# Layer 1's routing: batch 0's ranks counted ahead of the shared expert, its rows placed ahead of batch 1's choice

## The chip, the cores and the metric

One core of one Trainium2 chip runs the whole program. The metric is the device time of one execution in microseconds, the median of several runs; lower is better. All times below are microseconds unless marked ns, and times of day in a trace count from the start of the span.

## The reference, cut to what matters

Four layers are applied in turn to x (4 batches, 512 tokens, 256 features). The change touches the mixture of experts of layer 1 alone:

```python
x = x + L0_ffn(L0_cond(x))
x = x + L1_ffn(L1_cond(x))     # touched
x = x + L2_ffn(L2_cond(x))
x = x + L3_ffn(L3_cond(x))

def L1_ffn(x, ...):            # E = 15 experts, K = 3
    shared = relu(xt @ sW1 + sb1) @ sW2 + sb2
    probs = softmax(xt @ router_W + router_b)
    top_p, top_i = top_k(probs, K)
    cw = zeros((n, E)).at[arange(n)[:, None], top_i].set(top_p)
    h = relu(einsum('nd,edh->neh', xt, eW1) + eb1)
    ye = einsum('neh,ehd->ned', h, eW2) + eb2
    return shared + einsum('ned,ne->nd', ye, cw)
```

Every token goes to three of the 15 experts. The kernel's tables are 16 wide: column 0 stands for the shared expert, with the gate 1, and columns 1 to 15 for the routed ones.

## The kernel before, in words

Layers 0 and 1 are computed for two batches at a time: two pairs (`it` = 0 and 1), each with batches `u` = 0 and 1. Each engine has its own instruction stream, written out by hand in the order in which it is to run; nothing is scheduled by a program. An engine works strictly in its order, and it waits for the others at counting semaphores (`wait_ge`). Matrix products are made in three passes (`mm3`, lines 443, 446 and 447: high by high, low by high, high by low), so each operand has a rounded part (`_hi`) and a residue (`_lo`).

At the end of each pair layer 1's routing and shared expert run like this. On TensorE: the conditioned x of both batches (`cond1`, `cond1_rows`), the router's logits (`logits1`), and then, in this order, `shared_up(0)`, `rank(0)`, `shared_up(1)`, `rank(1)`, the shared expert's second product of both batches, and the transposed gates. `shared_up(u)` is 12 products of 512 columns. `rank(u)` (lines 989 to 1000) waits for the mask of the chosen experts (`l1_mask`) and makes 14 products of 16 columns in float32, which the trace shows as 28 matmul rows (lines 994, 996 and 999): ten count for every token how many earlier tokens of its batch chose each expert, and four sum the mask to give the batch's counts.

VectorE forms the mask: `logits_in(u)` (lines 2120 to 2126), then ScalarE's exponential (line 1565), then `choose(u)` (lines 2128 to 2155), a chain of 20 short instructions (softmax, the eight largest, their indices, the mask, the gates). `place_rows(u)` (lines 2157 to 2167) waits for `rank(u)` and turns ranks into row numbers: 12 short instructions, the first at line 2159 and the last, the cast to `idx`, at line 2166. It adds each batch's counts to `cnt`, so batch 0 comes first. Its order is `choose(0)`, `logits_in(1)`, `choose(1)`, `place_rows(0)`, the four residues of the shared expert (line 2223), `place_rows(1)`; in the first pair the splits of the next pair's x stand between. After the second pair `tile_table` (from line 2171) works out where each expert's rows end and which expert each of 38 tiles belongs to.

GpSimd scatters each token's row to the memory buffer `xs`, three times per token: 12 indirect DMAs per batch (`scatter`, line 685), 24 per pair. Those of batch `u` wait for its `idx`. The 24 of the first pair are issued four at a time between the weight splits of the second pair; the 24 of the second pair run in one go. GpSimd also makes residues of weights (`split`, lines 667 to 678): a cast to `w_hi` (line 674, or ScalarE's at line 1481) and a subtraction to `w_lo` (line 677). A split of chunk g must not begin before TensorE has begun chunk g - 2 (`w_begun`); the first product of `shared_up(0)` is such a beginning. SP loads the weights (line 507) as splits free their buffers.

After the second pair SP waits for the ends of the experts' rows (`tails_ready`), clears the rows behind them (`zero_tail`, lines 433 and 434; SP issues eight of the 15, ScalarE's queue seven), loads the weights of the first four tiles (lines 539 and 546), waits until all tails are cleared and all 48 scatters have landed (lines 551 and 552), and only then loads the first tile's rows from `xs` (line 557), which TensorE transposes (line 1040). The 38 expert tiles follow, then layers 2 and 3.

Of the kernel before, what the change touches and what calls it, by code (L numbers as in the profile page):

```python
# [117 lines left out]
def build(nc, A):  # L118
    with ExitStack() as ctx:
# [17 lines left out]
        def B(u, i):  # L137
            return bank[4 * u + i]
# [70 lines left out]
        def row(name, n):  # L209
            return rows[:, R[name]:R[name] + n]  # L210
# [229 lines left out]
        def mm3(out, sh, sl, mh, ml, first, last, begin=False):  # L440


            i = nc.tensor.matmul(out, sh, mh, start=first, stop=False)  # L443
            if begin:
                i.then_inc(w_begun.sem, 1)
            nc.tensor.matmul(out, sh, ml, start=False, stop=False)  # L446
            return nc.tensor.matmul(out, sl, mh, start=False, stop=last)  # L447
# [362 lines left out]
        def _(pe):  # L810
# [8 lines left out]
            def weights(g):  # L819
                pe.wait_ge(*w_ready(0, g + 1))  # L820
                return w_hi[g % W_SLOTS], w_lo[g % W_SLOTS]

            for it in range(PAIRS):
# [147 lines left out]
                def logits1(u):  # L971
                    pe.wait_ge(*l1c_h(it, 2 * u + 2))
                    pe.wait_ge(*rows_sb(it, 2 * u + 1))
                    for t in range(NT):
                        for k in range(KD):
                            mm = mm3(B(u, 2)[:, 16 * t:16 * t + 16], h_hi[u][:, k, tok(t)], h_lo[u][:, k, tok(t)],
                                     small_at(sm_hi, "router", k, E1), small_at(sm_lo, "router", k, E1),
                                     k == 0, k == KD - 1)
                    mm.then_inc(l1_logits.sem, 1)

                def shared_up(u):
                    for m in range(KD):
                        for k in range(KD):
                            cols = slice(D * k + P * m, D * k + P * m + P)
                            mm = mm3(B(u, m)[:], wh[:, cols], wl[:, cols], h_hi[u][:, k, :], h_lo[u][:, k, :],
                                     k == 0, k == KD - 1, begin=u == 0 and m == 0 and k == 0)
                    mm.then_inc(sh_up.sem, 1)

                def rank(u):
                    pe.wait_ge(*l1_mask(it, u + 1))  # L990
                    pe.wait_ge(*rows_sb(it, 2 * u + 2))
                    for t in range(NT):
                        out = B(u, 3)[:, 16 * t:16 * t + 16]
                        nc.tensor.matmul(out, earlier, mk[u][:, t, :], start=True, stop=t == 0)
                        for before_t in range(t):
                            nc.tensor.matmul(out, ones[:], mk[u][:, before_t, :], start=False,
                                             stop=before_t == t - 1)
                    for t in range(NT):
                        mm = nc.tensor.matmul(B(u, 3)[:, 64:80], ones[:], mk[u][:, t, :], start=t == 0,
                                              stop=t == NT - 1)  # L1000
                    mm.then_inc(rank_ready.sem, 1)
# [5 lines left out]
                cond1_rows(1)  # L1007
                logits1(1)
                wh, wl = weights(g0 + C_SHARED)
                shared_up(0)  # L1010
                rank(0)
                shared_up(1)
                rank(1)
                for u in U:
# [860 lines left out]
        def _(dve):  # L1875
# [46 lines left out]
            for it in range(PAIRS):  # L1922

                def step(ins):

                    n_step[0] += 1
                    ins.then_inc(dve_step.sem, 1)
                    dve.wait_ge(*dve_step(0, n_step[0]))
# [19 lines left out]
                def bc(col, n):  # L1948
                    return col.unsqueeze(2).broadcast_to([P, NT, n])
# [170 lines left out]
                def logits_in(u):  # L2120
                    dve.wait_ge(*l1_logits(it, u + 1))
                    step(v.tensor_tensor(lg[u][:, :, RE], B(u, 2)[:, 0:64].rearrange("p (t e) -> p t e", t=NT)[:, :, RE],
                                         row("rb", E1 - 1).unsqueeze(1).broadcast_to([P, NT, E1 - 1]), ALU.add))
                    step(v.tensor_reduce(st[u][:, 0, :], lg[u][:, :, RE], AX.X, ALU.max))
                    v.tensor_tensor(lg[u][:, :, RE], lg[u][:, :, RE], bc(st[u][:, 0, :], E1 - 1),
                                    ALU.subtract).then_inc(l1_exp_in.sem, 1)

                def choose(u):
                    dve.wait_ge(*l1_exp(it, u + 1))
                    step(v.tensor_reduce(st[u][:, 1, :], pe_[u][:, :, RE], AX.X, ALU.add))  # L2130
                    step(v.reciprocal(st[u][:, 2, :], st[u][:, 1, :]))
                    step(v.tensor_tensor(pe_[u][:, :, RE], pe_[u][:, :, RE], bc(st[u][:, 2, :], E1 - 1), ALU.mult))
                    for t in range(NT):
                        last = v.max(m8[u][:, t, :], pe_[u][:, t, RE])
                        if t < NT - 1:
                            n_step[0] += 1
                            last.then_inc(dve_step.sem, 1)
                    step(last)
                    for t in range(NT):
                        last = v.max_index(i8[u][:, t, :], m8[u][:, t, :], pe_[u][:, t, RE])  # L2140
                        if t < NT - 1:
                            n_step[0] += 1
                            last.then_inc(dve_step.sem, 1)
                    step(last)
                    step(v.tensor_copy(i8f[u][:], i8[u][:]))
                    step(chosen(mk, u, 0))
                    step(chosen(fb, u, 1))
                    step(v.tensor_tensor(mk[u][:, :, RE], mk[u][:, :, RE], fb[u][:, :, RE], ALU.add))
                    step(chosen(fb, u, 2))
                    v.tensor_tensor(mk[u][:, :, RE], mk[u][:, :, RE], fb[u][:, :, RE], ALU.add).then_inc(l1_mask.sem, 1)  # L2150
                    step(v.memset(rw[u][:, :, 0:1], 1.0))
                    dve.wait_ge(*l1_mask(it, u + 1))
                    v.tensor_tensor(rw[u][:, :, RE], pe_[u][:, :, RE], mk[u][:, :, RE],
                                    ALU.mult).then_inc(l1_cw.sem, 1)
                    step(v.tensor_copy(p3[:, 2 * it + u, :, :], m8[u][:, :, 0:TOP1]))

                def place_rows(u):
                    dve.wait_ge(*rank_ready(it, u + 1))
                    step(v.tensor_tensor(lg[u][:], B(u, 3)[:, 0:64].rearrange("p (t e) -> p t e", t=NT),
                                         cnt[:].unsqueeze(1).broadcast_to([P, NT, E1]), ALU.add))  # L2160
                    step(v.tensor_tensor(cnt[:], cnt[:], B(u, 3)[:, 64:80], ALU.add))
                    for j in range(TOP1):
                        step(chosen(fb, u, j))
                        step(v.tensor_tensor(fb[u][:, :, RE], fb[u][:, :, RE], lg[u][:, :, RE], ALU.mult))
                        step(v.tensor_reduce(idxf[:, :, j], fb[u][:, :, RE], AX.X, ALU.add))
                    v.tensor_copy(idx[:, 2 * it + u, :, :], idxf[:]).then_inc(idx1.sem, 1)  # L2166
                    dve.wait_ge(*idx1(it, u + 1))
# [35 lines left out]
                for u in U:  # L2203
                    for m in range(KD):
                        dve.wait_ge(*l1c_hi(it, 2 * u + m + 1))
                        v.scalar_tensor_tensor(h_lo[u][:, m, :], B(u, m)[:], vec("l1b", m),
                                               h_hi[u][:, m, :].bitcast(F32), ALU.add,
                                               ALU.subtract).then_inc(l1c_h.sem, 1)
                    for tp in range(2):
                        dve.wait_ge(*rows_ready(it, 2 * u + tp + 1))  # L2210
                        v.tensor_tensor(hrow[u][:, 2 * tp:2 * tp + 2, :],
                                        B(u, 2 + tp)[:].rearrange("p (t d) -> p t d", t=2),
                                        row("l1b", D).unsqueeze(1).broadcast_to([P, 2, D]),
                                        ALU.add).then_inc(rows_sb.sem, 1)
                    if u == 1:
                        choose(0)
                    logits_in(u)
                choose(1)
                place_rows(0)
                for u in U:  # L2220
                    for m in range(KD):
                        dve.wait_ge(*sh_hi(it, 2 * u + m + 1))
# [695 lines left out]
```

## Time and profile before

| what | value |
|---|---|
| median of 3 runs | 1478.0 us |
| the three runs | 1477.2, 1478.0 and 1488.79 us |
| the profiled execution, its time | 1488.24 us |
| the profiled execution, its span | 1486.4 us |
| mean granted TensorE clock in it | 0.921 of full speed |
| end of the first pair, routing | about 199 to 240 us of the span |
| end of the second pair, routing | about 420 to 458 us of the span |
| the first expert tile's transposes begin | 486.43 us of the span |

The profiled execution is a single one, and it is 10.24 us over the median of the runs. 1.84 us of its time lie outside the span. A row of the timeline reads: start, duration, engine, line, operation, written tile, read tiles, shape, count, and in brackets the idle time before it with what ended it. PEclk is the TensorE clock that was granted, 1.00 for 2.4 GHz and 0.50 for 1.2 GHz; a stretch in which it changed shows a value between.

### The profile page before, as it was taken

Reading aid. Unit: us, or ns where it says so; the run is one execution under the profiler, and the core shown is the slowest. Engines: PE = TensorE matmul, PEld = TensorE weight load, DVE = VectorE, ACT = ScalarE, POOL = GpSimd, SP = SyncE. Lnnn points to the kernel's source line nnn. Section 1 sums busy time; section 2 is a strip of 40 time slices with the busy share of each in tenths; the row PEclk is TensorE's granted clock in tenths of the full one; section 3 lists DMA queues with packets and bytes.
Section 4 is the critical chain, followed back from the end, with each engine's and each line's share of the span. In section 5 each row is a group of like instructions: output and inputs, shape, how many; then the busy total and the mean of one; then the engine's idle time right before and its main releaser. Section 6 shows DMA issues by size and latency. Waiting matters only on the chain.

```text
span 1486.4 us, 18666 instructions
## 1 busy us (share of the span) xinstructions
PE 1296.6 (87%) x6536; PEld 1100.2 (74%) x6536; DVE 1018.7 (69%) x1854; ACT 566.4 (38%) x952; POOL 627.7 (42%) x339
## 2 busy tenths in 40 slices
PE   5999899999893799936888999998899998996798
PEld 4998687898692699824776788776678787874686
DVE  7499677499763555545765433478848994799987
ACT  3301413301420688713445454533443334432231
POOL 4320104720006566575000654266436543565690
PEclk9899889899996899958999999999899999998799
DMA  5400002400007789852000636412312161232000
GB/s 185 154 18 28 29 15 71 142 22 8 1 4 234 223 267 303 269 182 65 17 0 1 230 131 236 182 64 106 131 61 93 70 241 59 77 121 100 0 1 29
DMA packets 57533, 154.96 MB, mean 104 GB/s; under 512 B 6992, under 2 KB 31072, under 8 KB 57312
## 3 DMA queue, kind: packets, MB, share of 16 engines
q1 hardware_dynamic: 49600, 136.08, 27.3%
q0 software_dynamic: 4608, 12.59, 2.6%
q10 hardware_dynamic: 3232, 5.11, 1.0%
q8 instruction: 52, 0.85, 0.2%
q14 instruction: 41, 0.34, 0.1%
HBM read 120.98 MB, written 32.77 MB: 103 GB/s over the span
## 4 chain that ended last, share of the span: by engine, by line
PE 48%; DVE 22%; issue 16%; POOL 5%; ACT 4%; SPq 2%; DMA 2%; another core or an unknown queue 1%; DVEq 0%; ACTq 0%; POOLq 0%
PE bank L443 15%; PE bank L447 14%; PE bank L446 14%; DVE G L496 3%; DVE bank L2424 2%; DVE F L2448 2%; DVE acc L2448 2%; POOL VW L496 1%; PE bank L1212 1%; POOL w_lo L677 1%; DVE acc L2717 1%; POOL xs L685 1%; PE bank L1040 1%; PE bank L861 1%
## 5 line engine op out<-in xcount | busy, mean ns | idle before, releaser
L443 PE MATMUL bank<-x_hi,w_hi 128*128 128x512 f32 (+1 forms) x560 | 218.3, 390 | 30.5 <-POOL w_lo L723 7.9
L446 PE MATMUL bank<-x_lo,w_hi 128*128 128x512 f32 (+1 forms) x560 | 212.8, 380 | 0.0
L447 PE MATMUL bank<-x_hi,w_lo 128*128 128x512 f32 (+1 forms) x560 | 212.5, 379 | 0.0
L723 POOL TENSOR_TENSOR w_lo<-raw,w_hi 128x1024 fp32r<-128x1024 f32 x36 | 89.3, 2480 | 193.6 <-ACT w_hi L1693 178.8
L443 PE MATMUL bank<-hid_hi,w_hi 128*128 128x512 f32 x328 | 133.7, 408 | 30.9 <-DVE hid_lo L2379 25.7
L443 PEld LDWEIGHTS bank<-x_hi,w_hi 128*128 128x128 f32 x560 | 109.9, 196 | 56.0 <-issue 18.3
L1794 ACT ACTIVATE hid_hi<-bank 128x512 fp32r<-128x512 f32 x96 | 57.5, 599 | 217.4 <-DVE bank L2424 217.4
L446 PE MATMUL bank<-hid_lo,w_hi 128*128 128x512 f32 x328 | 131.1, 400 | 0.0
L447 PE MATMUL bank<-hid_hi,w_lo 128*128 128x512 f32 x328 | 130.9, 399 | 0.0
L447 PEld LDWEIGHTS bank<-x_hi,w_lo 128*128 128x128 f32 x560 | 109.9, 196 | 19.2
L446 PEld LDWEIGHTS bank<-x_lo,w_hi 128*128 128x128 f32 x560 | 110.0, 196 | 17.7
L2424 DVE SCALAR_TENSOR_TENSOR bank<-G,skw,bank 128x512 f32<-128x512 f32 x64 | 48.1, 751 | 99.2 <-PE bank L447 94.6
L496 POOL TENSOR_TENSOR VW<-F,VW 128x1024 f32<-128x1024 f32 x32 | 77.0, 2409 | 82.5 <-DVE G L496 79.8
L443 PEld LDWEIGHTS bank<-hid_hi,w_hi 128*128 128x128 f32 x328 | 64.0, 195 | 52.4 <-DVE hid_lo L2379 30.1
L674 POOL CAST w_hi<-raw 128x1024 fp32r<-128x1024 f32 (+1 forms) x12 | 14.2, 1182 | 192.1 <-issue 182.1
L496 POOL TENSOR_TENSOR VW<-acc,VW 128x1024 f32<-128x1024 f32 x32 | 85.7, 2700 | 13.4 <-DVE F L2717 7.8
L677 POOL TENSOR_TENSOR w_lo<-raw,w_hi 128x1024 fp32r<-128x1024 f32 (+1 forms) x30 | 79.0, 2633 | 27.8 <-ACT w_hi L1481 26.0
L1788 ACT ACTIVATE G<-bank 128x512 f32<-128x512 f32 x96 | 57.3, 597 | 76.7 <-PE bank L447 76.6
L443 PE MATMUL bank<-w_hi,h_hi 128*128 128x384 f32 (+1 forms) x224 | 80.2, 358 | 2.7 <-DVE rw L2021 2.7
L2429 DVE TENSOR_TENSOR hid_lo<-bank,hid_hi 128x512 fp32r<-128x512 f32 x96 | 65.8, 685 | 22.1 <-ACT hid_hi L1794 21.9
L446 PE MATMUL bank<-w_lo,h_hi 128*128 128x384 f32 (+1 forms) x224 | 78.9, 352 | 0.0
L685 POOL DMA_INDIRECT xs<-G,idx x48 | 47.0, 979 | 75.2 <-DVE idx L2166 59.9
(467 smaller groups left out, 3538.7 us busy)
## 6 DMA issues: line engine op xcount, KB each, us to landing
raw<-in_skill SPq DMA_DIRECT2D x32, 768.0 KB
raw<-in_l1e SPq DMA_DIRECT2D x20, 513.0 KB
base<-xs SPq DMA_DIRECT2D x38, 256.0 KB, 4.6
ys<-F SPq DMA_DIRECT2D x38, 256.0 KB, 4.9
VW<-in_l1e SPq DMA_DIRECT2D x18, 513.0 KB, 5.0
w_hi<-kept SPq DMA_DIRECT2D x12, 768.0 KB, 4.3
w_lo<-kept SPq DMA_DIRECT2D x12, 768.0 KB, 5.9
raw<-in_l0c SPq DMA_DIRECT2D x12, 512.0 KB
```

The lines of the kernel that those rows point to most:

```text
L443: i = nc.tensor.matmul(out, sh, mh, start=first, stop=False)
L446: nc.tensor.matmul(out, sh, ml, start=False, stop=False)
L447: return nc.tensor.matmul(out, sl, mh, start=False, stop=last)
L496: return eng.tensor_tensor(dst, a, b, ALU.mult)
L677: nc.gpsimd.tensor_tensor(w_lo[s][:, 0:n], raw_at(g)[0][:, 0:n], w_hi[s][:, 0:n].bitcast(F32), ALU.subtract).then_inc(w_ready.sem, 1)
L685: nc.gpsimd.indirect_dma_start(A["xs"], bass.IndirectOffsetOnAxis(ap=idx[:, 2 * it + u, t, j:j + 1], axis=0), hrow[u][:, t, :], None).then ...
L723: nc.gpsimd.tensor_tensor(lo[:, UP3], src[:, UP3], hi[:, UP3].bitcast(F32), ALU.subtract).then_inc(w_up_ready.sem, 1)
L1788: nc.scalar.activation(gelu3[g % 2], PB[g % 2][0][:], ACT.Gelu_apprx_tanh).then_inc(g3_gelu.sem, 1)
L1794: nc.scalar.activation(hid_hi[0][:, g % HID3, :], PB[g % 2][1][:], ACT.Copy).then_inc(g3_hi.sem, 1)
L2424: v.scalar_tensor_tensor(PB[g % 2][1][:], gelu3[g % 2], skw[:, b, j:j + 1] if j < 2 else 1.0, PB[g % 2][1][:], ALU.mult, ALU.mult).then_in ...
L2429: v.tensor_tensor(hid_lo[0][:, g % HID3, :], PB[g % 2][1][:], hid_hi[0][:, g % HID3, :].bitcast(F32), ALU.subtract).then_inc(g3_hid.sem, 1)
L2448: return v.tensor_reduce(dst, src, AX.X, ALU.add)
```

## The change

On TensorE `rank(0)` is issued ahead of `shared_up(0)`; on VectorE `place_rows(0)` is issued ahead of `choose(1)`. Both hold in both pairs. Nothing else is touched: no instruction is added or removed, and no wait.

```diff
@@ TensorE, in the loop over pairs @@
                 logits1(1)
                 wh, wl = weights(g0 + C_SHARED)
+                rank(0)
                 shared_up(0)
-                rank(0)
                 shared_up(1)
                 rank(1)
@@ VectorE, in the loop over pairs @@
                     if u == 1:
                         choose(0)
                     logits_in(u)
+                place_rows(0)
                 choose(1)
-                place_rows(0)
                 for u in U:
```

## Rows read from the trace of the kernel before

**Rows 1.** The page: busy time of TensorE, and the chain by engine.

```profile
PE 1296.6 (87%) x6536; PEld 1100.2 (74%) x6536; DVE 1018.7 (69%) x1854; ACT 566.4 (38%) x952; POOL 627.7 (42%) x339
...
PE 48%; DVE 22%; issue 16%; POOL 5%; ACT 4%; SPq 2%; DMA 2%; another core or an unknown queue 1%; DVEq 0%; ACTq 0%; POOLq 0%
```

**Rows 2.** Windows: stretch, length, then busy time by engine, PEclk, DMA share, GB/s.

```profile
211.00:216.50 5.50, 5.50 (x15) 4.34 (x16) 4.78 (x14) 0.26 (x2) 3.42 (x2) 0.50 0.01 3
216.50:220.00 3.50, 3.50 (x28) 3.47 (x29) 2.73 (x23) 2.24 (x4) 0.00 (x0) 0.92 0.48 150
220.00:224.30 4.30, 4.30 (x15) 3.42 (x13) 3.79 (x14) 0.00 (x0) 0.50 (x1) 0.60 0.00 0
432.80:436.90 4.10, 4.10 (x13) 3.25 (x14) 3.32 (x22) 0.25 (x1) 0.00 (x0) 0.67 0.00 0
436.90:440.00 3.10, 3.10 (x30) 3.10 (x28) 1.99 (x14) 2.24 (x4) 0.00 (x0) 1.00 0.00 0
440.00:442.80 2.80, 2.80 (x14) 2.29 (x14) 2.26 (x11) 0.00 (x0) 0.00 (x0) 1.00 0.00 0
458.00:486.40 28.40, 0.00 (x0) 0.00 (x0) 1.38 (x2) 1.26 (x2) 16.14 (x16) 0.53 0.79 255
```

**Rows 3.** Timeline of VectorE, first pair: mask of batch 0, two long steps, first placing.

```profile
211.83 0.22 DVE L2150 TENSOR_TENSOR mk<-mk,fb 128x60 f32<-128x60 f32 x1
212.16 0.88 DVE L2153 TENSOR_TENSOR rw<-pexp,mk 128x60 f32<-128x60 f32 x1
...
213.66 1.84 DVE L2125 TENSOR_TENSOR lg<-lg,st 128x60 f32<-128x60 f32 x1
...
219.95 0.23 DVE L2159 TENSOR_TENSOR lg<-bank,cnt 128x64 f32<-128x64 f32 x1 [0.40 <-PE bank L999]
```

**Rows 4.** Timeline of GpSimd, first pair: one split, first scatter, next split.

```profile
211.93 1.04 POOL L674 CAST w_hi<-raw 128x1024 fp32r<-128x1024 f32 x1 [32.78 <-issue]
213.04 2.38 POOL L677 TENSOR_TENSOR w_lo<-raw,w_hi 128x1024 fp32r<-128x1024 f32 x1
223.80 1.18 POOL L685 DMA_INDIRECT xs<-G,idx  x1 [8.37 <-DVE idx L2166]
...
244.00 2.57 POOL L677 TENSOR_TENSOR w_last<-raw,w_last 128x1024 fp32r<-128x1024 f32 x1 [15.16 <-ACT w_last L1481]
```

**Rows 5.** Timeline of VectorE, second pair: masks, placing of batch 0, expert ends.

```profile
433.75 0.22 DVE L2150 TENSOR_TENSOR mk<-mk,fb 128x60 f32<-128x60 f32 x1
...
435.45 0.22 DVE L2130 TENSOR_REDUCE st<-pexp 128x4 f32<-128x60 f32 x1 [0.32 <-ACT pexp L1565]
...
438.55 0.22 DVE L2150 TENSOR_TENSOR mk<-mk,fb 128x60 f32<-128x60 f32 x1
...
440.20 0.23 DVE L2159 TENSOR_TENSOR lg<-bank,cnt 128x64 f32<-128x64 f32 x1 [1.02 <-PE bank L999]
...
442.95 0.17 DVE L2166 CAST idx<-idxf 128x12 uint32<-128x12 f32 x1
...
449.06 0.17 DVE L2171 CAST tails<-cnt 128x15 uint32<-128x15 f32 x1
```

**Rows 6.** Timeline of GpSimd, second pair: first and last of 24 scatters.

```profile
443.91 1.01 POOL L685 DMA_INDIRECT xs<-G,idx  x1 [51.55 <-DVE idx L2166]
...
475.11 0.96 POOL L685 DMA_INDIRECT xs<-G,idx  x1 [0.30 <-issue]
```

**Rows 7.** Chain of waits, second pair: start, duration, what (SPq is SP's queue).

```profile
455.26 0.37 SPq L434
...
455.88 0.70 SPq L433
...
479.16 0.14 SPq L539
...
481.83 4.55 DMA base<-xs
```

**Rows 8.** DMA queues from 477.5 to 481: packets, MB, share (q0 carries the scatters).

```profile
DMA packets 160, 0.59 MB, mean 169 GB/s; under 512 B 16, under 2 KB 16, under 8 KB 160
...
q1 hardware_dynamic: 160, 0.59, 69.4%
```

## The prediction, made before the change was run

> **What bounds the kernel now.** I read the page first, then the windows and timelines of the two stretches in which the moved code runs, then the chain of waits between the second pair and the expert tiles. Over the whole span TensorE is busy 87% and makes up 48% of the chain [rows 1], but that average says little here. The edited lines run twice, some 25 us each time, and the two places have different limits.
>
> At the end of the first pair TensorE is never idle: from 211.0 to 224.3 it is busy in every stretch [rows 2]. A hole made in it there goes to the end. GpSimd has time: after the first four scatters, from 223.80 on, it stood idle 15.16 us before the split at 244.00, which waited for ScalarE [rows 4].
>
> At the end of the second pair the limit comes later: from 458.0 to 486.4 TensorE does nothing at all [rows 2]. It waits for the first tile's rows, which SP asks for at 481.83 and which land 4.55 later [rows 7]. Two things lead there. One is GpSimd's 24 scatters, the first at 443.91, the last from 475.11 to 476.07 [rows 6]. The other is SP's own list of tail clearings and weight loads, which begins when the experts' ends are known, at 449.06 + 0.17 = 449.23 [rows 5]. The second one ended last in this execution. From 477.5 to 481 the queue of the scatters moved nothing [rows 8], so they had landed, while SP was still issuing at 479.16 [rows 7]. SP was slow: instructions that took 0.37 at 455.26 took 0.70 from 455.88 [rows 7], up to 479.16.
>
> **The change, first pair.** Nothing is added; what changes is who waits. Moved are 14 small products past 12 large ones on TensorE, and 12 short VectorE steps past 20. The logits end at 211.0, where the first stretch of rows 2 begins. Now `rank(0)` is next, and the mask is written at 211.83 + 0.22 = 212.05 [rows 3]: a new hole of 1.05. `rank(0)` took 3.5 at PEclk 0.92 and 3.1 at 1.00; at 1.2 GHz no row shows it, and twice 3.1 is 6.2 as its upper bound [rows 2]. I take 3.8, as the clock was 0.50 from 211.0 to 216.5, after back-to-back products, and these small ones come after a pause. It ends at 215.9.
>
> `shared_up(0)` and `shared_up(1)` then run in one go. At the rows' own durations, 5.5 + 4.3, they end at 225.7; at 2.4 GHz they would need 2 x 2.8, at 1.2 GHz 2 x 5.5 [rows 2]. Meanwhile VectorE starts to place at 216.0. The 12 steps last from 440.20 to 443.12 [rows 5], 2.9. A price comes on top. What waits behind `shared_up(0)` is GpSimd's split of chunk 14, which began 0.93 after it, at 211.93 [rows 4]. It moves to about 216.8, beside the placing. Beside it two VectorE steps took 0.88 and 1.84 instead of 0.22 [rows 3, 5]: 2.3 in all, and the second ended at 215.50, just after the subtraction on GpSimd at 215.42 [rows 4]. I move these 2.3 from `choose(0)` and `logits_in(1)` to the placing, which so ends at 221.2. `choose(1)` has its mask 3.3 after its start (435.45 to 438.77 [rows 5]): 224.5. TensorE needs that mask at 225.7, so it does not wait for it.
>
> The Trainium skill, page "SBUF — State Buffer", section "Who interferes with whom", has a rule that speaks against this move: a VectorE instruction with two SBUF inputs and a GpSimd instruction that reads SBUF exclude each other for a whole instruction. The two long steps are of that kind, and the trace agrees with it (1.84 instead of 0.22). By the rule the placing would be held up to the split's end at 220.3, with some eight steps of 2.9/12 left, and the mask would come at 225.5: the sum stays, but even with the large products at 2.4 GHz the first pair would lose 1.2.
>
> So `rank(1)` starts at 225.7 instead of 224.3: **+1.4**. Bounds: with full clock everywhere TensorE waits for the mask, at best without any holding up (221.5, a gain of 2.8), with it 223.8 (a gain of 0.5); at 1.2 GHz throughout 212.05 + 6.2 + 11.0 = 229.3, a loss of 5.0. I take +1.4, from the rows of these very stretches. GpSimd's four scatters come a little earlier, at no gain, since the split behind them waits for ScalarE until 244 [rows 4]. SP's load behind the moved split starts some 4.8 later, near 220.4; GpSimd splits its chunk only after the one of 244.00 [rows 4], and without that cover of over 20 us it would cost the 4.8. ScalarE's relu of batch 0 also starts later, but its residue now stands behind `choose(1)` anyway.
>
> **The change, second pair.** Logits end at 432.8 [rows 2], the mask is there at 433.75 + 0.22 = 433.97 [rows 5]: a hole of 1.2. `rank(0)` at 3.8 ends at 437.8 (bounds 437.1 and 440.2). The placing runs from 437.9 to 440.8 instead of 440.20 to 443.12. No split runs beside it: GpSimd had been idle 51.55 us when it got its first index [rows 6]. **The scatters start 2.3 earlier** (bounds 3.0 and none); their own 32.16, from 443.91 to 476.07 [rows 6], stay, since batch 1's index comes long before the thirteenth. So they end at 473.8.
>
> The price is at the other end. `choose(1)` starts at 440.8 instead of 435.45, and its mask is ready at 444.1. TensorE ends both `shared_up` at 437.8 + 4.1 + 2.8 = 444.7 [rows 2], `rank(1)` at 447.8. The residues, 3.0 in all (443.12 to 446.1, the latter 2.9 before 449.06), fit in front of that. The second placing runs 447.9 to 450.85, and the experts' ends come at 450.9 instead of 449.06: **+1.8**. At full clock VectorE alone sets it, and its pause for `rank(0)` leaves +0.8; at 1.2 GHz it is +8 and more (third rival).
>
> SP starts 1.8 later, has the same list, and asks for the first rows at 483.6. The earlier scatters then hide behind it: they had 3 us to spare already.
>
> **Sum.** +1.4 + 1.8 = +3.2 on 1488.24 gives 1491.4 for an execution like the profiled one, which lay 10.24 above the median. On the median: 1478.0 + 3.2 = **1481.2**, 0.2% slower. About 1% is what a measurement of this kernel can tell from no change, so this counts as no change.
>
> **Rivals.**
>
> *The scatters end it (faster).* Place: SP's wait for the 48 scatters. It decides as soon as SP gets there before the last one has landed. For it: SP's slowness, from 455.88 to 479.16, stands in one execution that lay 10 us over the median; at 0.37 for each instruction these 23.3 would be 12.3, and SP would be there near 471. Against it: in this execution SP came 3 us after them [rows 7, 8], and starts 1.8 later now. Price: +1.4 - 2.3 = -0.9, **1477.1**. A weaker form: SP's slow phase ends with the scatters, 2.3 earlier, at 476.9. SP is then 1.8 + 2.3 = 4.1 behind, six slow instructions, which cost 1.5 at the fast pace (0.14 and 0.37 in rows 7): the first rows are asked for at 476.9 + 1.5 + 2.7 = 481.1, -0.7, with the first pair 1478.7.
>
> *The move misses its aim.* If `rank(0)` runs at 1.2 GHz its 6.2 eats the lead: batch 0's index comes at 443.1, as before, and the scatters start no earlier. The rest is the forecast's with 2.4 more in each pair, so **1486.0**. For it: the clock was 0.50 and 0.67 in the stretches where `rank(0)` now falls. Against it: it rose to 1.00 by 436.9, and the pause comes first.
>
> *The clock stays down (slower).* Two `shared_up` now follow each other with no small products between. If all this runs at 1.2 GHz the first pair loses 5.0, and in the second `rank(1)` ends at 440.2 + 11.0 + 3.1 = 454.3 instead of 446.1: +8.2, in all +13.2, **1491.2**. It decides where PEclk is 0.50 from the end of `rank(0)` to the start of `rank(1)`. Against it: the same 12 products took 2.8 at 1.00 in the second pair [rows 2].
>
> **How the numbers follow.** Forecast 0.45, scatters with its weaker form 0.35, missed aim 0.12, clock 0.05; 0.03 for a shift of the clock further on. All but the last two stay within 1% (1463.2 to 1492.8). The range: at the low end the full-clock bounds with the scatters last, -0.5 - 3.0, 1474.5, and 1.5 more for the clock further on: 1473. At the high end the missed aim at 1486.0, and the before's own run of 1488.79, as a median of three may fall on such a run: 1490. Faster by over 1%: 0.02, for a clock shift; slower by over 1%: 0.04, half of the clock rival and such a shift; within: 0.94.
>
> **What would show it.** Right: TensorE idle about 1 us ahead of line 994 in both pairs; in the second pair, all shifted by the first one's loss, the first scatter near 441.6 instead of 443.91; the cast of `tails` near 450.9; SP with no wait at lines 551 and 552; line 1040 of the first tile some 3 us later. Wrong: SP waiting for scatters, or its slow phase gone or moved; steps of `place_rows(0)` of over 1 us in the second pair; PEclk at 0.50 through both `shared_up`; a changed total with these stretches unchanged.

## The result and the profile after

Over 25 runs of each kernel the change takes 1494.34 us in the median and the kernel before 1485.56: the ratio is 1.0059, with a 95% interval of 1.0040 to 1.0077. The change costs 8.8 us (5.9 to 11.4), where +3.2 was forecast. The kernel before also lies higher over these runs than the 1478.0 of the three runs on which the prediction put its range; only the difference is discussed here.

The profiled execution of the changed kernel took 1489.96 us, with a span of 1488.1, that is 1.7 over that of before. What single spans hide, the stretches show. From the first step of the logits on VectorE to the next pair's first gated step the first pair took 43.93 instead of 37.93. From the same step to the first transposes of line 1040 the second pair took 64.93 instead of 60.76. That is 6.0 + 4.2; 1.1 came back ahead of the first pair, 1.3 between the two and 6.0 behind line 1040, where the unchanged rest took 994.0 to 1005.4 in the 14 profiles of this study. So a single execution says little about the whole.

The page's line of busy time already tells the kind of loss: the same 6536 products kept TensorE busy 12.2 longer than in [rows 1].

```profile
PE 1308.8 (88%) x6536; PEld 1109.4 (75%) x6536; DVE 1015.2 (68%) x1854; ACT 566.3 (38%) x952; POOL 629.3 (42%) x339
```

The windows of the changed kernel, which answer [rows 2]. The columns are stretch, length, busy time of TensorE, of its weight loads, of VectorE, ScalarE and GpSimd, then PEclk, DMA share and GB/s:

```profile
209.30:223.00 13.70, 12.56 (x46) 11.23 (x46) 7.80 (x28) 0.71 (x2) 3.46 (x2) 0.50 0.05 7
...
217.00:225.20 8.20, 8.20 (x25) 6.46 (x25) 7.31 (x30) 2.24 (x4) 4.64 (x3) 0.64 0.22 64
225.20:229.50 4.30, 3.50 (x31) 3.21 (x29) 4.07 (x12) 2.24 (x4) 2.90 (x3) 1.00 0.31 112
436.20:442.40 6.20, 6.17 (x29) 6.20 (x30) 0.97 (x6) 0.25 (x1) 0.00 (x0) 0.50 0.00 0
442.40:450.60 8.20, 8.20 (x25) 6.44 (x26) 6.91 (x38) 2.24 (x4) 3.58 (x4) 0.64 0.13 48
450.60:453.80 3.20, 3.20 (x30) 3.20 (x29) 1.47 (x3) 2.24 (x4) 0.93 (x2) 1.00 0.12 41
458.00:494.20 36.20, 8.00 (x24) 3.33 (x22) 8.15 (x18) 2.32 (x4) 18.27 (x17) 0.60 0.76 250
```

The clock stood at 0.50 for 13.7 in one piece, from the end of the logits through the pause and all of `rank(0)` into the large products. `rank(0)` fills the fourth line of the fence (436.2 to 442.4): TensorE is busy throughout, and the same 14 products that took 3.1 at 1.00 in [rows 2] take 6.2. The two `shared_up` follow in 8.3 and 8.2, in a stretch in which the clock rose (0.64), and `rank(1)` behind them runs at 1.00 in 3.2.

TensorE's timeline of the changed kernel, in both pairs:

```profile
211.07 1.00 PE L994 MATMUL bank<-mk,base 128*128 128x16 f32 x4 [1.14 <-issue]
...
226.29 0.62 PE L994 MATMUL bank<-mk,base 128*128 128x16 f32 x4 [0.80 <-issue]
237.86 5.09 PE L1030 MATMUL bank<-G,K 16*128 16x512 f32 x8 [0.24 <-ACT G L1577]
436.23 1.00 PE L994 MATMUL bank<-mk,base 128*128 128x16 f32 x4 [1.26 <-issue]
```

The pauses of 1.14 and 1.26 ahead of `rank(0)` are the forecast's 1.05 and 1.2. The 0.80 ahead of the first pair's `rank(1)` is a wait that was not forecast. With it `rank(1)` begins 16.36 after the end of the logits (226.29 against 211.07 - 1.14 = 209.93). Before it was 12.98 (224.12 against 210.78 + 0.36 = 211.14), by TensorE's timeline of the kernel before, which shows the last product of the logits in both pairs, the first row of `rank(1)`, and line 1030:

```profile
210.78 0.36 PE L447 MATMUL bank<-sm_hi,h_lo 128*128 128x16 f32 x1
...
224.12 0.51 PE L994 MATMUL bank<-mk,base 128*128 128x16 f32 x4
...
235.60 3.70 PE L1030 MATMUL bank<-G,K 16*128 16x512 f32 x8 [0.24 <-ACT G L1577]
...
432.55 0.36 PE L447 MATMUL bank<-sm_hi,h_lo 128*128 128x16 f32 x1
```

VectorE's timeline of the changed kernel, first pair:

```profile
217.24 0.23 DVE L2159 TENSOR_TENSOR lg<-bank,cnt 128x64 f32<-128x64 f32 x1 [5.09 <-PE bank L999]
...
218.46 0.69 DVE L2118 TENSOR_TENSOR fb<-rows,i8f 128x60 f32<-128x60 f32 x1
219.18 2.41 DVE L2164 TENSOR_TENSOR fb<-fb,lg 128x60 f32<-128x60 f32 x1
...
226.02 0.22 DVE L2150 TENSOR_TENSOR mk<-mk,fb 128x60 f32<-128x60 f32 x1
```

And GpSimd's, first pair:

```profile
217.97 1.10 POOL L674 CAST w_hi<-raw 128x1024 fp32r<-128x1024 f32 x1 [39.91 <-issue]
219.15 2.36 POOL L677 TENSOR_TENSOR w_lo<-raw,w_hi 128x1024 fp32r<-128x1024 f32 x1
```

The split has moved beside the placing, as forecast, and holds up two of its steps: 0.69 + 2.41 instead of 0.44, 2.66 in all. The second ends at 221.59, just after GpSimd's subtraction at 221.51. The rule of the Trainium skill that the prediction weighed ("SBUF — State Buffer", "Who interferes with whom") agrees with this too.

The second pair. VectorE's timeline, first and last step of the first placing, and the experts' ends:

```profile
442.39 0.23 DVE L2159 TENSOR_TENSOR lg<-bank,cnt 128x64 f32<-128x64 f32 x1 [5.09 <-PE bank L999]
...
445.14 0.17 DVE L2166 CAST idx<-idxf 128x12 uint32<-128x12 f32 x1
...
456.78 0.17 DVE L2171 CAST tails<-cnt 128x15 uint32<-128x15 f32 x1
```

GpSimd's timeline, first and last of the 24 scatters:

```profile
446.10 1.01 POOL L685 DMA_INDIRECT xs<-G,idx  x1 [50.08 <-DVE idx L2166]
...
477.82 0.96 POOL L685 DMA_INDIRECT xs<-G,idx  x1 [0.30 <-issue]
```

The logits end here at 436.23 - 1.26 = 434.97. The first index stands at 445.14, 10.17 later; before it was 442.95 against 432.55 + 0.36 = 432.91, 10.04 later. The first scatter starts 11.13 after the logits; before, 11.00 [rows 5, 6]. The move was to bring the scatters forward, and counted from the logits they start when they did before. The tails come 21.81 after the logits instead of 16.15.

The chain of waits of the changed kernel, second pair, answers [rows 7]:

```profile
458.07 0.70 issue
...
480.73 0.70 SPq L434
...
482.41 0.37 SPq L434
...
487.78 0.02 SPq L552
...
488.55 5.58 DMA base<-xs
```

SP again goes through its list without a stop for the scatters and asks for the first rows. From the cast of `tails` to the first transposes it takes 37.40 (before: 37.37).

### The profile page after: what moved, and what is told of

It is laid out like the page before. It is cut to its first block, busy times and chain, and to the rows that moved or that the text cites. A ratio compares the mean times of both kernels' runs of the same rounds, so it can differ in the third digit from the quotient of the medians.

```text
span 1488.1 us, 18666 instructions
## 1 busy us (share of the span) xinstructions
PE 1308.8 (88%) x6536; PEld 1109.4 (75%) x6536; DVE 1015.2 (68%) x1854; ACT 566.3 (38%) x952; POOL 629.3 (42%) x339
## 4 chain that ended last, share of the span: by engine, by line
PE 49%; DVE 22%; issue 16%; POOL 5%; ACT 4%; DMA 2%; SPq 1%; another core or an unknown queue 1%; DVEq 0%; POOLq 0%; ACTq 0%
PE bank L443 15%; PE bank L447 14%; PE bank L446 14%; DVE G L496 3%; DVE bank L2424 3%; DVE acc L2448 2%; DVE F L2448 2%; DVE acc L2717 1%; POOL VW L496 1%; PE bank L1040 1%; POOL w_lo L677 1%; POOL xs L685 1%; PE bank L1212 1%; DVE acc L2580 1%
## 5 line engine op out<-in xcount | busy, mean ns | idle before, releaser
L674 POOL CAST w_hi<-raw 128x1024 fp32r<-128x1024 f32 (+1 forms) x12 | 14.3, 1188 | 197.2 <-issue 170.0
L447 PE MATMUL bank<-w_hi,h_lo 128*128 128x384 f32 (+1 forms) x224 | 78.8, 352 | 0.0
```

## The experiments

**My theory:** the 14 products of `rank(0)`, where they now stand, run at 1.2 GHz all through, and that is the missing 2.3 in each pair; VectorE's and SP's parts are as forecast. **Its rivals:** the pause ahead of `rank(0)` makes the loss, not the products; or the two `shared_up` in a row keep the clock down; or VectorE's half, with GpSimd's split beside it, is what costs.

Microseconds for a whole kernel, below, are its ratio less one, times the median of before beside it (1485.56 to 1489.02). All stretches in this table are read from timelines, as above: from VectorE's first step of the logits to the next pair's first gated step (first pair) or to the first transposes of line 1040 (second pair); the tails are counted from the second pair's first logits step. Unchanged code scatters in it: the first pair took 35.1 to 39.2 where nothing of it was edited, the second 60.8 and 62.5. Part of this scatter lies ahead of the edited lines: from VectorE's first step to the end of the logits most profiles took 5.6 to 6.0, but four first pairs (pair1_only, split_late, thin_early, ups_first) and three second ones (before, pair0_only, ups_first) 7.1 to 7.3.

| kernel | ratio to before, 95% | first pair | its time at 0.50 | `rank(0)`, both pairs | second pair | tails | tails to line 1040 |
|---|---|---|---|---|---|---|---|
| before | | 37.93 | 13.65 | 3.59, 3.19 | 60.76 | 23.39 | 37.37 |
| the change | 1.0059 (1.0040 to 1.0077) | 43.93 | 23.89 | 6.12, 6.12 | 64.93 | 27.54 | 37.40 |
| pe_only | 1.0032 (1.0010 to 1.0055) | 39.61 | 17.07 | 6.13, 6.12 | 63.95 | 26.34 | 37.61 |
| dve_only | 1.0077 (1.0050 to 1.0104) | 44.69 | 23.89 | 3.34, 3.57 | 66.57 | 29.29 | 37.28 |
| pair0_only | 1.0051 (1.0028 to 1.0074) | 44.06 | 23.89 | 6.12, 3.19 | 62.47 | 23.42 | 39.05 |
| pair1_only | 1.0045 (1.0026 to 1.0065) | 39.23 | 16.65 | 3.61, 6.12 | 65.45 | 27.48 | 37.96 |
| fill3 | 1.0038 (1.0016 to 1.0059) | 44.21 | 23.89 | 6.16, 5.99 | 65.44 | 26.78 | 38.66 |
| hole | 1.0025 (1.0003 to 1.0047) | 42.42 | 23.75 | 3.19, 3.20 | 65.33 | 26.23 | 39.11 |
| split_late | 1.0026 (1.0005 to 1.0047) | 41.13 | 20.37 | 6.13, 6.13 | 65.79 | 27.50 | 38.29 |
| thin_early | 1.0111 (1.0077 to 1.0145) | 48.16 | 30.24 | 3.74, 3.76 | 68.97 | 31.52 | 37.45 |
| thin_late | 1.0087 (1.0059 to 1.0116) | 43.65 | 20.48 | 3.81, 5.43 | 69.24 | 31.83 | 37.42 |
| ups_first | 1.0023 (1.0000 to 1.0046) | 42.20 | 23.69 | 3.41, 3.33 | 64.48 | 26.36 | 38.12 |
| tails_first | 0.9977 (0.9949 to 1.0005) | 35.10 | 6.83 | 3.19, 3.19 | 55.84 | 19.54 | 36.30 |
| tails_first_2 | 0.9994 (0.9970 to 1.0017) | 35.14 | 6.83 | 3.19, 3.19 | 56.76 | 19.48 | 37.29 |

**Each half alone.** pe_only is the kernel before with TensorE's part of the change, dve_only with VectorE's.

```diff
 pe_only                      dve_only
+                rank(0)     +                place_rows(0)
                 shared_up(0)                 choose(1)
-                rank(0)     -                place_rows(0)
```

> Only TensorE's half of the change: rank(0) ahead of shared_up(0); VectorE keeps choose(1) ahead of place_rows(0). Theory clock: the loss of the whole change (8.8 us) comes from TensorE's pause for the mask and the thin rank(0) behind it, in which the granted clock stays at 1.2 GHz, 13.7 us long instead of 6.8 and 3.4 in the two pairs; so it is nearly all here, +6 to +9 us, with PEclk 0.50 through rank(0) and shared_up(0). Rival order: the loss comes from VectorE's order, which makes the mask of batch 1 late (GpSimd's split holds up the placing); then only the two pauses are left here, +2 to +2.5 us.

> Only VectorE's half: place_rows(0) ahead of choose(1), while TensorE keeps shared_up(0) ahead of rank(0). VectorE then waits for rank(0) before it may choose for batch 1, and TensorE waits for the mask of batch 1 ahead of rank(1): from the rows of before about 1.9 us in the first pair (mask at 226.2 instead of needed at 224.3) and 3.6 us in the second (446.4 instead of 442.8). Theory clock: these pauses and no more, +5 to +6 us, clock as before. Rival order: as much as the whole change or more, +8 to +10 us.

TensorE's half alone costs 4.8, less than my theory expected and more than its rival, and has the whole slow `rank(0)`: a window of pe_only over just these products, with full busy time at 0.50.

```profile
210.34:216.47 6.13, 6.13 (x29) 6.13 (x30) 4.26 (x29) 0.25 (x1) 0.00 (x0) 0.50 0.01 3
```

VectorE's half alone is dearer than the whole, 11.5, above both expectations: `choose(1)` then waits for a `rank(0)` that still stands behind `shared_up(0)`, and TensorE waits for its mask. TensorE's timeline of dve_only, `rank(1)` of the first pair:

```profile
223.78 0.91 PE L994 MATMUL bank<-mk,base 128*128 128x16 f32 x4 [2.04 <-DVE mk L2150]
```

Behind this wait `rank(1)` took 6.03 and in the second pair 5.21, at a mean clock of 0.51 and 0.60, which no sum had. So each half costs, and VectorE's is dear without TensorE's. That TensorE's half is cheaper alone than with VectorE's (4.8 against 8.8) is not clear of the intervals.

**Each pair alone.** The change under `if it == 0` (pair0_only) or `if it == 1` (pair1_only), the old order otherwise.

```diff
+                if it == 0:
+                    rank(0)
                 shared_up(0)
-                rank(0)
+                if not it == 0:
+                    rank(0)
```

> The whole change in the first pair alone. Theory clock: +4 to +6 us, of which the stretch from the first logits step (line 2122) to the first gated step of the next pair (line 1971), 37.9 us before and 43.9 after, shows 6. Rival order: here GpSimd's split stands beside the placing, so nearly all of the loss is here, +7 to +9, and almost none in the second pair. Forecast of the prediction: +1.4.

> The whole change in the second pair alone, where no split stands beside the placing. Theory clock: +3 to +5 us; the stretch from the second pair's first logits step (line 2122) to the first tile's transposes (line 1040) was 60.8 us before and 64.9 after. Rival order: about nothing, +0 to +1. Forecast of the prediction: +1.8.

7.6 and 6.7 us, with intervals of some 3 each way, so which pair costs more is not settled; that both cost is. Both lie above what my theory expected, and together they make 14.3 where the whole change made 8.8; the traces do not explain that (6.1 and 4.7 by the table). `rank(0)` takes 6.12 exactly where it was moved and 3.19 or 3.61 where it was not.

**Is it the pause, or the place?** fill3 is the changed kernel with the first three large products ahead of `rank(0)`, so that TensorE has work while the mask is made. hole is the kernel before with the pause alone.

```diff
 fill3                                         hole
+  shared_up(0, range(0, 1))                  +  pe.wait_ge(*l1_mask(it, 1))
   rank(0)                                       shared_up(0)
-  shared_up(0)
+  shared_up(0, range(1, 2 * KD))
```

> The whole change, but the first three of shared_up(0)'s twelve products stay ahead of rank(0), so that TensorE has 1.3 us of large products in the pause for the mask. Theory clock by the pause: with no pause the granted clock comes back to 1.00 as in before, rank(0) takes some 3.5 us instead of 6.0, and 4 to 6 us of the change's 8.8 come back. Rival, clock by the thin products: rank(0) stays at 6.0 and only the pause itself (1.1 us a pair) comes back, some 2 us. Rival order: as the change, +8 to +9 us.

> The kernel before with one wait added: TensorE waits for the mask of batch 0 ahead of shared_up(0), and nothing changes its order. Theory clock by the pause: the granted clock stays at 0.50 longer behind the pause than in before, +3 to +6 us. Rival, clock by the thin products behind the pause: only the pause itself, 1.1 us a pair, +2 to +2.5 us.

In fill3's second pair TensorE does not pause, and `rank(0)` still takes 6.0. (The whole costs 5.7, between 2.4 and 8.8, so what the spared pause gave back is not clear of noise.) The window of fill3 over `rank(0)`, second pair:

```profile
435.69:441.68 5.99, 5.99 (x30) 5.99 (x30) 0.79 (x5) 0.25 (x1) 0.00 (x0) 0.50 0.00 0
```

In its first pair a pause of 3.54 stayed: the first large product lets GpSimd's split begin, and this now holds up `choose(0)`. The window of hole over `rank(0)`, second pair, behind a pause of 1.34 and 12 large products:

```profile
441.78:444.98 3.20, 3.20 (x30) 3.20 (x29) 0.00 (x0) 2.24 (x4) 0.00 (x0) 1.00 0.00 0
```

So the pause is not what makes `rank(0)` slow; its place in front of the large products is. The pauses of 1.0 and 1.3 are not free either: the whole took 3.7 more. The interval of that, 0.4 to 7.0, takes in their own length, so that a pause costs more than itself is not shown. hole's first pair took 4.5 more, with 10.1 more at 0.50, but right behind the pause the clock stood at 0.50 for 6.8, as before; the 10.1 more lie behind 226.7 us.

**Small products without any wait.** 14 unused products of 16 columns added to the kernel before, ahead of `shared_up(0)` (thin_early) or behind it (thin_late).

```diff
+                for i in range(14):
+                    nc.tensor.matmul(B(0, 3)[:, 96:112], ones[:], ones[:, 0:16], start=True, stop=True)
                 shared_up(0)
```

> The kernel before with 14 more float32 products of 16 columns (the shape of rank(0), into an unused corner of its bank, result unused) right behind the second batch's logits, where the change puts rank(0); no wait is added. Theory, clock by thin products: behind the logits, thin themselves, the clock is at 1.2 GHz and thin products do not bring it back: the 14 take 6.0 us, not 3.1, and the clock returns only some 6 us into the large ones; per pair +5 to +6, in the second pair the tails come 5 to 6 later; +9 to +12 in all. Rival, a fixed price at the clock that is there anyway: 3.1 to 4 a pair, +6 to +8.

> The same 14 products, but behind shared_up(0), right ahead of rank(0). Theory, clock by thin products: the large ones have brought the clock back, so the 14 take 3.1 us at 1.00; +3 a pair, tails 3.1 later in the second one; +5 to +7 in all. Rival, place does not matter: the same as the early ones within 2 us.

The window of thin_early over the added products, first pair; then that of thin_late:

```profile
210.18:216.31 6.13, 6.13 (x30) 6.13 (x31) 5.05 (x34) 0.25 (x1) 0.00 (x0) 0.50 0.01 3
```

```profile
214.02:217.21 3.19, 3.19 (x31) 3.19 (x29) 2.63 (x20) 2.05 (x5) 0.19 (x1) 1.00 0.53 153
```

The same 14 products, with nothing to wait for: 6.1 behind the logits, 3.2 behind 12 large ones (3.6 in the second pair). The whole of thin_early is 16.5 us slower, where 9 to 12 were expected. In thin_late the cost came later: while `rank(0)` ran behind the added products the clock fell again (`rank(0)` took 3.81 and 5.43), and the whole is 13 us slower, about twice what was expected.

**Do two `shared_up` in a row keep the clock down?** ups_first is the kernel before with both ahead of `rank(0)` and `rank(1)`.

```diff
                 shared_up(0)
-                rank(0)
                 shared_up(1)
+                rank(0)
                 rank(1)
```

> The kernel before with both shared_up in one go and both ranks behind them; VectorE as before. Theory, clock by thin products: 24 large products in a row end the 0.50 stretch as soon as before (under 7 us long) and both ranks run at 1.00, 3.1 to 3.3 us each; batch 0 is placed later, tails 2.6 later in the second pair; +2.6 to +4 in all. Rival of the prediction, two shared_up in a row keep the clock down: 0.50 through both, 10 us and more, +8 or more.

No: in the first pair the clock was at 0.50 for 3.4 of the run of large products, and `rank(0)` behind them took 3.4. But `rank(1)`, now right behind `rank(0)`, did not stay at 1.00 as expected, so that the whole, 3.4 us, lies in the expected 2.6 to 4 by luck. Windows of ups_first over `rank(0)` and `rank(1)`, first pair:

```profile
218.54:221.95 3.41, 3.41 (x30) 3.41 (x29) 2.20 (x17) 2.99 (x6) 0.00 (x0) 0.92 0.13 54
221.79:227.92 6.13, 6.13 (x30) 6.13 (x31) 5.46 (x17) 0.00 (x0) 1.71 (x2) 0.50 0.05 17
```

**GpSimd's split out of the placing's way.** split_late is the changed kernel with the split released by the last product of `shared_up(1)`.

```diff
-   begin=u == 0 and m == 0 and k == 0)
+   begin=u == 1 and m == KD - 1 and k == KD - 1)
```

> The whole change, but GpSimd is let into its split of chunk 14 only at the last products of shared_up(1), so that nothing on GpSimd stands beside the placing of batch 0 in the first pair. Theory: the two long steps of the placing (0.69 and 2.41 us instead of 0.22) go, the mask of batch 1 comes 2.6 us earlier, TensorE's 0.80 us wait ahead of rank(1) goes; -1 us, or -4 us if that short wait is what brings the clock down again behind it. Rival: the hold-up was hidden, no change of the first pair's stretch.

VectorE's timeline of split_late, the same two steps as above:

```profile
218.30 0.22 DVE L2118 TENSOR_TENSOR fb<-rows,i8f 128x60 f32<-128x60 f32 x1
218.55 0.22 DVE L2164 TENSOR_TENSOR fb<-fb,lg 128x60 f32<-128x60 f32 x1
```

The hold-up is gone, `rank(1)` no longer waits, and the first pair takes 41.13, 2.8 less than with the change. `rank(0)` is as slow as ever. This profile is one of those with late logits: counted from their end the first pair takes 33.96, with the change 38.09, before 31.96, so 4.1 of 6.1 are back. pe_only, in which `rank(1)` does not wait either, takes 33.83. The whole of split_late costs 3.9 instead of 8.8, though the intervals overlap. So the third rival has a part in the first pair: with the split out of the placing's way two thirds of the loss there are gone, by these profiles.

**The tails earlier.** tails_first is the kernel before, with the cast of `tails` right behind the last sum of the counts, ahead of the second placing's other steps; tails_first_2 is the same once more.

```diff
                     step(v.tensor_tensor(cnt[:], cnt[:], B(u, 3)[:, 64:80], ALU.add))
+                    if it == PAIRS - 1 and u == 1:
+                        v.tensor_copy(tails[:], cnt[:, 1:E1]).then_inc(tails_ready.sem, 1)
```

> The kernel before with one cast moved: in the second pair the experts' ends (tails) are written right behind the counts, ahead of the other ten steps of batch 1's placing, 2.5 us earlier. Theory: SP's list ends the second pair, so all of it moves: -2 to -2.5 us, and line 1040's first transposes come 2.5 us earlier against the logits. Rival: the scatters end it, 0.

> The kernel before with the experts' ends written right behind the counts, once more, since the first measurement's interval (0.9949 to 1.0005) reached no change. Theory, SP's list ends the second pair: -2.5 us or a little more, ratio 0.998. Rival, the first measurement was the clock's scatter: 1.000.

The tails come 3.9 earlier and the first transposes 4.9 and 4.0 earlier, by the table. Counted from the end of the logits it is 2.5, and 3.6 and 2.6, with the scatters where they were. So SP's list ends this stretch in the kernel before, and starting it sooner pays there, but only up to the scatters: SP then gets to line 552 before they have landed and waits 6.07 and 1.5. The chain of waits of tails_first, where the last scatter ran until 471.31, then that of tails_first_2, in which the wait ends with the landing of the last scatter:

```profile
465.99 0.71 SPq L546
466.70 6.07 issue
472.77 0.02 SPq L552
```

```profile
469.73 4.28 DMA xs<-G,idx
...
474.02 0.02 SPq L552
```

In the whole time both intervals reach no change; a version that beats the kernel before is not shown.

## Why the prediction was wrong, by its own steps

**The step that failed: "I take 3.8" for `rank(0)`.** It is the forecast's term for these 14 products in both pairs, and they took 6.12 in both, its upper bound: 2.3 more, twice. The reason given, that the clock of 0.50 came "after back-to-back products, and these small ones come after a pause", does not hold: with the pause (pe_only, the change) and without it (fill3's second pair, thin_early) they ran at 0.50 throughout. In every run the clock is at 0.50 from near the end of the logits on. Over both pairs of the 14 profiles this stretch lasted 3.4 to 6.8 in the 16 places where all 12 large products come next, and 10.2 to 13.7 in the 12 where small ones come first (in fill3 behind three large ones). It ended while large products ran or up to 0.9 behind 12 of them, and never while small ones ran ahead of them. Before the change `shared_up(0)` stood there: the low clock fell on work that brought it back, and `rank(0)` found it at 0.92 and 1.00.

**First pair: +1.4 forecast, +6.0 found.** Up to the start of `rank(1)` it is +3.4 (16.36 against 12.98), and the terms can be followed. The slow `rank(0)` adds 2.3 to the forecast. Both `shared_up` took 8.3 instead of 9.8, which takes 1.5 off. Then a second step failed: TensorE "does not wait" for batch 1's mask. The mask was put at 224.5 and came at 226.24, in a pair whose logits end 1.1 earlier: 2.8 late, 2.3 of it from `rank(0)`, which VectorE waits for. With the large products done sooner the wait is there, 0.80 by the timeline. (The forecast took 13.3, by the edges of its windows, for the 12.98 of before; that is 0.3 more.) The price of the split was right (2.3 forecast, 2.66 found). The other 2.75 lie behind the start of `rank(1)`, where the sum had nothing: line 1030 took 5.09 instead of 3.70, and the next pair's first products behind it 1.3 more. A window of the changed kernel there, and then one of the kernel before from line 1030 to the first gated step:

```profile
240.02:246.85 6.83, 6.83 (x13) 3.81 (x12) 2.60 (x4) 0.94 (x1) 0.00 (x0) 0.50 0.00 0
```

```profile
235.60:243.10 7.50, 7.50 (x25) 4.63 (x26) 2.75 (x4) 2.53 (x4) 0.00 (x0) 1.00 0.01 2
```

Of the 4.1 that split_late has back, 0.7 lie ahead of `rank(1)` and 3.4 behind its start, where the clock stood at 0.50 for 3.4 instead of the change's 10.2. The wait alone does not bring such a stretch: all ten profiles with an edited first pair have 3.4 to 6.8 at 0.50 between the start of line 1030 and the gated step, seven of them without a wait ahead of `rank(1)`, and the four with an unedited one have none. What brings it stays open.

**Second pair: +1.8 forecast, +4.2 found by the table, +5.7 counted from the logits.** Counted from the logits the tails are 3.7 later than forecast (21.81 against 450.9 - 432.8 = 18.1): 2.3 for `rank(0)`, and 1.35 because both `shared_up` took 8.25 instead of 6.9, as their clock had not come back yet. The logits ended 1.5 nearer to their first step on VectorE (5.73 against 7.25), so that +4.15 is left in the table. It is the profile of before that stands out in this: tails_first, with nothing edited up to there, has 5.90 too. "The scatters start 2.3 earlier" failed with the same term: by the logits they start at the same time.

**SP's list ends it, and hides the scatters:** right for this change. SP had no wait at line 552, in the change and in eleven more profiles, and from tails to first transposes it took 36.3 to 39.1 in all 14 profiles, whether the first scatter came sooner or later. The rival in which the scatters end it falls here; with SP's list 2.5 earlier (both tails_first) it is what happened. Its weaker form falls too: SP's slow phase did stay with the scatters, but all of it lies within the list, before and after, and moving it inside the list changed nothing here (last section).

**The rivals.** "The move misses its aim" is what happened, at a chance of 0.12: `rank(0)` at 1.2 GHz, an index no earlier, 2.4 more in each pair, 8.0 in all against 8.8 measured. Some of that nearness is luck, as the mask wait and the clock behind `rank(1)` were in none of the terms, and shorter large products took some off. "The clock stays down" through both `shared_up` falls: ups_first shows them in a row with the clock back, and in the change itself `rank(1)` ran at 1.00.

The evidence for the right rival stood in the prediction: 0.50 and 0.67 in the very stretches into which `rank(0)` was moved [rows 2]. It was set aside for a pause, whose effect no row of before showed.

## What to carry to other kernels

When a product is moved, price it at the granted clock of the stretch it moves into, and ask what stood there: small products that ride on a clock which larger ones have just brought back may pay double in front of them, though TensorE is busy all the time. Look too at what another engine does beside a step's new place: with GpSimd's split out of the placing's way, split_late's first pair had 4.1 of its 6.1 back, in one profile. And before a producer is brought forward, see whether its consumer waits for it at all: SP did not wait for the scatters, so there was nothing to gain at that end as long as its own list began no sooner.

## What the runs showed of the hardware that was not expected

**A busy TensorE with a clock that does not rise.** Products of 16 columns kept TensorE busy without a gap and yet ran at 0.50 for 6.0 to 6.2, in the windows of five kernels above; behind 12 large products the same ones ran at 1.00 in hole and in thin_late's first pair. The falls of the clock lie near the ends of such products too: in the first pair of before it went to 0.50 at 210.25, 220.49 and 227.31, where the logits end at 211.14, `rank(0)` at 219.84 and `rank(1)` at 227.31. What makes the difference for the clock was not tried.

**SP's slow phase belongs to the scatters.** SP's steps of 0.70 begin 11.97 after the first scatter before the change (455.88 against 443.91) and 11.97 after it with the change (458.07 against 446.10); in twelve of the 14 profiles it is 11.4 to 13.5. In the two tails_first runs a single step of 0.70 stands 5.0 behind the first scatter and the next 11.5 and 13.1 behind it. In all 14 the phase ends 1.9 to 3.4 after the last scatter. They last 23.3 before (to 479.16) and 23.4 after (to 481.43). The rest of SP's list, up to the first transposes, took 14.1 before (6.8 ahead of the slow phase, 7.3 behind) and 14.0 after (1.3 and 12.7). That is how the list comes to 37.4 both times, though the scatters stand 5.5 earlier in it. What slows SP while GpSimd scatters was not tried and stays open.
